# A gated feed-forward loop gets a new order on five engines, a third PSUM bank for each up product, and a cast shared by two engines

## What was changed

Every engine but TensorE gets a new order, written as one `row_block` per tile and unrolled. Each up product has three banks instead of two. The maxima of `h` are taken over two slices at once. Of rounded `h`, ScalarE casts columns 0 to 1023 and VectorE the rest. ScalarE now runs the plane tanh before the last SiLU of the tile, and GpSimd runs `sum_planes(n)` before `h_norm(n)`. GpSimd's norms have fewer instructions, and `xc`, `mv` and the row scales have more buffers. TensorE's own order stays. The core of the diff:

```diff
+        NUP = 3
+        psA, psB, psO, psX = core.bank[0:3], core.bank[3:6], core.bank[6], core.bank[7]
...
-            for n in range(NT):
-                h_turn(n, n % 2)
+            def row_block(n):
+
+                if n >= 1:
+                    h_turn(n - 1, (n - 1) % 2)
...
+                if n >= 2:
+                    turn_n(n - 2)
                 if n + 2 < NT:
                     sp.wait_ge(s["plane_sub"], n + 1)
                     load_planes(n + 2, n % 2)
-                if n == 1:
-                    sp.wait_ge(s["bias_made"], 1)
...
+            def product(n, k):
+
+                p, i = n % 2, NSL * n + k
+                dve.wait_ge(s["sil"], i + 1)
+                dve.wait_ge(s["b_mm"], i + 1)
+                dve.tensor_tensor(h[:, p, k * SL:(k + 1) * SL], sil[:, k % 2, :], psB[i % NUP][:], ALU.mult).then_inc(s["h"], 1)
+
+            def h_maximum(n, half):
+
+                p = n % 2
+                dve.wait_ge(s["h"], NSL * n + 2 * half + 2)
+                dve.tensor_reduce(hmax[:, p, half:half + 1], h[:, p, 2 * half * SL:2 * (half + 1) * SL], AX.X, ALU.max,
                                   apply_absolute_value=True).then_inc(s["hmax"], 1)
...
-                dve.tensor_scalar(hq[:], h[:, p, :], -ROUND, None, ALU.add).then_inc(s["hq"], 1)
+                dve.tensor_scalar(hq[:, 2 * SL:], h[:, p, 2 * SL:], -ROUND, None, ALU.add).then_inc(s["hq"], 1)
...
+            def row_block(n):
+
+                p = n % 2
+                if n >= 1:
+                    product(n - 1, 3)
+                    h_maximum(n - 1, 1)
+                    h_sums(n - 1, 1 - p)
+                if n < NT:
+                    product(n, 0)
+                    if n + 3 < NT:
+                        statistics(n + 3)
+                    product(n, 1)
+                if n >= 1:
+                    h_scale(n - 1, 1 - p)
+                if n < NT:
+                    h_maximum(n, 0)
+                    product(n, 2)
+                    if n + 2 < NT:
+                        scale(n + 2)
+                if n >= 1:
+                    h_cast(n - 1, 1 - p)
+                if n >= 2:
+                    residual(n - 2, p)
...
-                fence(pool, s["pool_fence"])
-                b = sbb[:, p:p + 1]
...
+                hc.link(pool.tensor_scalar(he[:], hs[:], s_sq[:, q:q + 1], RMS_EPS, ALU.mult, ALU.add))
                 hc.link(pool.tensor_tensor(r3[:], he[:], core.neg_half[:, 0:1], ALU.pow))
...
-                pool.tensor_scalar(rb[:], r3[:], b, None, ALU.mult).then_inc(s["rb"], 1)
+                pool.tensor_scalar(rb[:], r3[:], sbb[:, q:q + 1], None, ALU.mult).then_inc(s["rb"], 1)
...
+            def row_block(n):
+
+                if n >= 1:
+                    h_norm(n - 1)
+                if n + 3 < NT:
+                    norm(n + 3)
+                if n < NT:
+                    sum_planes(n, n % 2)
+                if n == 1:
+                    bias_steps()
...
-            h_norm(0, 0)
-            norm(3)
...
-            with pool.Fori(1, NT // 2 - 1) as i:
-                h_norm(2 * i - 1, 1)
-                norm(2 * i + 2)
-                sum_planes(2 * i - 1, 1)
-                h_norm(2 * i, 0)
-                norm(2 * i + 3)
-                sum_planes(2 * i, 0)
...
+            for n in range(NT + 1):
+                row_block(n)
...
-            def silu(n, p, k):
...
+            def silu(n, k):
+                i, q = NSL * n + k, n % 4
...
+                wait_count(act, s["h"], i - 1)
+                wait_count(act, s["sq"], i - 1)
+                act.activation(sil[:, k % 2, :], psA[i % NUP][:], ACT.Silu, scale=sa[:, q:q + 1]).then_inc(s["sil"], 1)
...
+            def h_cast(n, p):
+                act.wait_ge(s["yh"], NSL * n + 2)
+                if n >= 1:
+                    act.wait_ge(s[f"hT{1 - p}"], 16 * ((n - 1) // 2 + 1))
+                act.activation(hq[:, 0:2 * SL], h[:, p, 0:2 * SL], ACT.Copy, bias=-ROUND).then_inc(s["hq_a"], 1)
...
+            def row_block(n):
+
+                if n >= 1:
+                    square(n - 1, 3)
+                if n < NT:
+                    silu(n, 0)
+                    silu(n, 1)
+                    square(n, 0)
+                    if n + 1 < NT:
+                        x_evac(n + 1, (n + 1) % 2)
+                    square(n, 1)
+                    silu(n, 2)
+                if n >= 1:
                     for q in range(NSL):
-                        h_round(prev, 1 - p, q)
-                square(n, p, 0)
-                silu(n, p, 1)
-                if nxt is not None:
-                    x_evac(nxt, 1 - p)
-                square(n, p, 1)
-                silu(n, p, 2)
-                if norm is not None:
-                    y_round(norm)
-                square(n, p, 2)
-                silu(n, p, 3)
-                square(n, p, 3)
+                        h_round(n - 1, (n - 1) % 2, q)
+                    h_cast(n - 1, (n - 1) % 2)
...
+                if n < NT:
+                    square(n, 2)
+                    if n + 2 < NT:
+                        y_round(n + 2)
+                    plane_tanh(n)
+                    silu(n, 3)
...
-            with act.Fori(1, NT // 2 - 1) as i:
-                body(2 * i, 0, 2 * i - 1, 2 * i + 1, 2 * i + 2)
-                plane_tanh(2 * i, i, 0)
-                body(2 * i + 1, 1, 2 * i, 2 * i + 2, 2 * i + 3)
-                plane_tanh(2 * i + 1, i, 1)
...
+            for n in range(NT + 1):
+                row_block(n)
...
+                i = NSL * n + k
...
-                wait_count(pe, s["sil"], NSL * n + k - 1)
+                wait_count(pe, s["sil"], i - NUP + 1)
                 for c in range(EC):
-                    mm = pe.matmul(psA[k % 2][:], xqT[:, p, c, :], w_up(0, k)[:, c, :], start=(c == 0), stop=(c == EC - 1))
+                    mm = pe.matmul(psA[i % NUP][:], xqT[:, p, c, :], w_up(0, k)[:, c, :], start=(c == 0), stop=(c == EC - 1))
...
-                wait_count(pe, s["h"], NSL * n + k - 1)
...
-                    mm = pe.matmul(psB[k % 2][:], xqT[:, p, c, :], w_up(1, k)[:, c, :], start=(c == 0), stop=(c == EC - 1))
+                    mm = pe.matmul(psB[i % NUP][:], xqT[:, p, c, :], w_up(1, k)[:, c, :], start=(c == 0), stop=(c == EC - 1))
```

More of the change, by code:

```diff
@@ L1071, in phase2 @@
         br, ba, bs = (sb(n, [P, EC]) for n in ("b_br", "b_ba", "b_bs"))
[L1073 to L1077, removed]
+        stats, mv = sb("f_stats", [P, 6]), sb("f_mv", [P, 2, 2])
+        veps, amax, ms, ms_eps, m, rm, cq = (sb("f_" + n, [P, 1]) for n in ("veps", "amax", "ms", "ms_eps", "m", "rm", "cq"))
+        rstd, r2 = sb("f_rstd", [P, 2]), sb("f_r2", [P, 2])
+        sa, sbb, s_sq = sb("f_sa", [P, 4]), sb("f_sb", [P, 4]), sb("f_s_sq", [P, 4])
+        xc, y = sb("f_xc", [P, 2, E]), sb("f_y", [P, E])
         xqT = sb("f_xqT", [P, 2, EC, P], BF16)
@@ L1082, in phase2 @@
         hT = sb("f_hT", [P, 2, FC, P], BF16)
-        hmax, hss = sb("f_hmax", [P, 2, NSL]), sb("f_hss", [P, 2, NSL])
-        hm, hs, hv, he, r3, rb, m3, rm3, c3 = (
-            sb("f_" + n, [P, 1]) for n in ("hm", "hs", "hv", "he", "r3", "rb", "m3", "rm3", "c3"))
+        hmax, hss = sb("f_hmax", [P, 2, 2]), sb("f_hss", [P, 2, NSL])
+        hm, hs, he, r3, rb, m3, rm3, c3 = (
+            sb("f_" + n, [P, 1]) for n in ("hm", "hs", "he", "r3", "rb", "m3", "rm3", "c3"))
         out_s = sb("f_out_s", [P, 2])
@@ L1091, in phase2 @@
         wsum = sb("plane_sum", [P, EC * E])
-        psA, psB, psO, psX = core.bank[0:4:2], core.bank[1:4:2], core.bank[6], core.bank[7]
-        names = ("chain h_chain hmax fence pool_chain pool_h_chain pool_fence mv xc r2 cq sab y x_tr x_ev a_mm b_mm sil h sq "
-                 "hs rb c3 yh hq hT0 hT1 o_mm res stored staged plane_in0 plane_in1 plane_th plane_sub plane_chain plane_sum plane_out fence_sp "
+        NUP = 3
+        psA, psB, psO, psX = core.bank[0:3], core.bank[3:6], core.bank[6], core.bank[7]
+        names = ("chain st_chain h_chain hmax fence pool_chain pool_h_chain pool_fence mv xc r2 cq sab y x_tr x_ev a_mm b_mm sil h sq "
+                 "hs rb c3 yh hq hq_a hT0 hT1 o_mm res stored staged plane_in0 plane_in1 plane_th plane_sub plane_chain plane_sum plane_out fence_sp "
                  "tail_sq tail_var tail_ln tail_exp tail w_up1 w_up2 w_up3 w_down vec_in bias_in mask_th small bias_clip bias_sign bias_made bias_out").split()
@@ L1141, in h_turn @@
                 sp.wait_ge(s["hq"], n + 1)
+                sp.wait_ge(s["hq_a"], n + 1)
                 sp.dma_start_transpose(hT[:, p], hq[:]).then_inc(s[f"hT{p}"], 16)
-            for n in range(NT):
-                h_turn(n, n % 2)
+            def row_block(n):
+                if n >= 1:
+                    h_turn(n - 1, (n - 1) % 2)
+                if n == 2:
+                    sp.wait_ge(s["bias_made"], 1)
+                    sp.dma_start(core.gb_d.rearrange("(p c) -> p c", c=EC), br[:]).then_inc(s["bias_out"], 16)
```

(170 more changed lines are left out.)

## The computation

```python
def activation_quant(x):
    scale = 127.0 / jnp.clip(jnp.max(jnp.abs(x), axis=-1, keepdims=True), EPS, None)
    return jnp.clip(jnp.round(x * scale), -128, 127) / scale
...
def bitlinear(x, w):          # w1, w2: (2048, 512); w3: (512, 2048)
    xn = rmsnorm(x)
    xq = xn + jax.lax.stop_gradient(activation_quant(xn) - xn)
    wq = w + jax.lax.stop_gradient(weight_quant(w) - w)
    return jnp.einsum('bsi,oi->bso', xq, wq)
...
h = jax.nn.silu(bitlinear(x, w1)) * bitlinear(x, w2)
return bitlinear(h, w3)
...
x = x + jnp.tanh(g_ffn[0]) * _L0_ffn_ref(_layernorm(x, axis=-1), L0_ffn_w1, L0_ffn_w2, L0_ffn_w3)
```

## Baseline

| what | us |
|---|---|
| device time, median of three | 1364.85 |
| the profiled execution, and its span | 1364.19, 1362.5 |
| FFN, first up product to last down product | 350.94 to 604.11 |
| 419.1 to 581.3 (162.20): busy PE, DVE, ACT, POOL | 128.90, 115.91, 108.74, 102.32 |
| 16 matmuls of one down product without a gap | 3.45 (579.32 to 582.77) |
| four transposes of the next tile | 0.60 |
| ACT, mean of one SiLU, square, round of a slice | 0.667, 0.622, 0.710 |
| ACT, mean of one `y_round` | 0.722 |
| DVE, mean of one product, one slice maximum | 0.683, 0.686 |

### Profiler output for the unedited kernel

The page is one execution under the profiler, slowest core; times in us unless marked ns, Lnnn a source line. Parts: engine busy times, 40 slices in busy tenths (PEclk is TensorE's granted clock), DMA queues, the critical chain, the costliest instruction groups (busy, mean ns, idle before and its releaser), DMA issues. The chain is left out here.

```text
span 1362.5 us, 22354 instructions
## 1 busy us (share of the span) xinstructions
PE 1204.3 (88%) x7097; PEld 936.8 (69%) x7114; DVE 924.1 (68%) x1834; ACT 757.9 (56%) x1768; POOL 627.7 (46%) x636
## 2 busy tenths in 40 slices
PE   3999999999577778747899999999999999999688
PEld 3788888888233333315678888888888888888466
DVE  6678888883667777637667666666666666675375
ACT  3787777763466676636545454554555545455221
POOL 4225888885566666513233333333333333333143
PEclk8999999999789999989999999999999999999989
DMA  6464445432835644430300101010010101000143
GB/s 208 150 227 140 143 160 178 147 110 70 186 70 152 176 128 91 103 103 36 109 24 17 55 8 54 23 54 23 15 47 15 54 23 54 23 16 8 39 132 123
DMA packets 112711, 119.10 MB, mean 87 GB/s; under 512 B 67073, under 2 KB 71169, under 8 KB 112385
## 3 DMA queue, kind: packets, MB, share of 16 engines
q1 hardware_dynamic: 112640, 118.21, 28.7%
HBM read 75.20 MB, written 28.31 MB: 76 GB/s over the span
## 5 line engine op out<-in xcount | busy, mean ns | idle before, releaser
L1876 ACT ACTIVATE pr<-bank,s_nbias,q_scale 128x256 f32<-128x256 f32 x256 | 141.0, 561 | 208.3 <-DVE s_nbias L1709 208.3
L1805 POOL TENSOR_TENSOR pr<-pr,p_rden 128x512 f32<-128x512 f32 x64 | 98.9, 1546 | 193.6 <-DVE p_rden L1713 193.6
L1801 POOL TENSOR_TENSOR q_scale<-q_me,neg_half 128x4 f32<-128x4 f32 x64 | 64.7, 1011 | 122.1 <-DVE q_me L1692 122.1
L1721 DVE TENSOR_TENSOR pT_lo<-bank,pT_hi 128x512 fp32r<-128x512 f32 x128 | 82.3, 684 | 51.3 <-ACT pT_hi L1885 49.6
L1794 POOL TENSOR_TENSOR q_sq<-q_raw 128x512 f32<-128x512 f32 x64 | 67.1, 1048 | 105.6 <-ACT q_raw L1864 105.6
L1713 DVE RECIPROCAL p_rden<-p_den 128x4 f32<-128x4 f32 x64 | 11.4, 178 | 152.0 <-ACT pr L1876 152.0
L438 DVE SCALAR_TENSOR_TENSOR D<-bank,D 128x384 f32<-128x384 f32 x128 | 70.2, 553 | 61.4 <-PE bank L961 53.0
L1937 PE MATMUL bank<-wo_hi,oT_hi 128*128 128x512 f32 x256 | 102.7, 401 | 9.3 <-DVE wo_lo L1658 7.1
L1937 PE MATMUL bank<-wq_hi,a_xT_hi 128*128 128x512 f32 x256 | 106.6, 416 | 1.7 <-DVE a_xT_lo L1677 1.7
L1937 PE MATMUL bank<-wo_hi,oT_lo 128*128 128x512 f32 x256 | 102.0, 399 | 0.0
L1937 PE MATMUL bank<-wo_lo,oT_hi 128*128 128x512 f32 x256 | 101.8, 398 | 0.0
(11 more groups left out here) (288 smaller groups left out, 3741.8 us busy)
## 6 DMA issues: line engine op xcount, KB each, us to landing
w_stage<-in_L_ffn_w SPq DMA_DIRECT2D x48, 512.0 KB, 3.9
w_int_scratch<-w_stage_int SPq DMA_DIRECT2D x24, 256.0 KB, 2.3
x_res<-in_x SPq DMA_DIRECT2D x8, 512.0 KB, 6.3
ctx_in<-in_ctx SPq DMA_DIRECT2D x8, 512.0 KB, 5.7
kT_scratch<-kT_out SPq DMA_DIRECT2D x8, 512.0 KB, 3.5
v_scratch<-v_out SPq DMA_DIRECT2D x8, 512.0 KB, 4.6
planes<-in_L_ffn_pweight SPq DMA_DIRECT2D x16, 256.0 KB, 3.8
planes<-in_L_ffn_nweight SPq DMA_DIRECT2D x16, 256.0 KB, 3.6
```

Of the source, the lines that this page charges most:

```text
L1721: dve.tensor_tensor(pT_lo[:, j, :], psP[j][:], pT_hi[:, j, :].bitcast(F32), ALU.subtract).then_inc(s["p_lo"], 1)
L1801: pool.tensor_tensor(q_scale[:, p, :], q_me[:], core.neg_half[:, 0:GH], ALU.pow).then_inc(s["q_rs"], 1)
L1805: pool.tensor_tensor(pr[:, GH // 2:], pr[:, GH // 2:], rden[:, GH // 2:].unsqueeze(2).to_broadcast([P, GH // 2, S]), ALU.mult).then_inc(s[ ...
L1876: last = act.activation(pr[:, h, :], psS[h // 2][:, (h % 2) * S:(h % 2 + 1) * S], ACT.Exp, bias=nbias[:, h:h + 1], scale=q_scale[:, p, h:h ...
```

## On the chip

The kernel now needs 2.9% less time.

The changed kernel takes 1324.85 us (median of four, 1324.67 to 1326.75) against 1365.03 us for the kernel before. The ratio is 0.9706, with a 95% interval of 0.969 to 0.9723: 40.2 us faster, outside the forecast range of 1328 to 1352. The profiled execution spans 1322.4 us. The title's five engines are four, SyncE (which issues the transfers), VectorE, GpSimd and ScalarE: TensorE keeps its order.

The account below looks back on a forecast made before the run. A new ring through GpSimd's plane sums was to set the FFN tile at 13.0 us, saving about 1.7 us a tile, 22 over 13 tiles. With about 2 from start and drain, 24 off 1364.85 gives 1341 us, range 1328 to 1352.

Parts of the forecast that it names:

- no engine was full: In the FFN before the change: a tile takes 14.75 us, while TensorE needs about 11.
- ScalarE's wait ahead of the rounds: Each FFN tile, ScalarE waits 1.6 us for the scale of h; SiLUs and squares would fill that wait.
- a ring through GpSimd's plane sums: Steady FFN tile: plane sums, norm, scale, rounds, cast, tanh, square and y_round add to 12.7 us, with handovers 13.0.
- The plane sums: On GpSimd, before the norm of h of the same tile: 4.5 us in the forecast ring.
- ScalarE's five steps: In the forecast ring: rounds 2.56 us, cast 1.04, tanh 1.04, square 0.62 and y_round 0.72.
- Norm, scale and handovers: In the forecast ring: norm and scale of h 2.2 us; handovers raise the whole from 12.7 to 13.0.
- ScalarE's own work would give 12 us a tile: The other way, if plane sums hide: ScalarE sets the FFN tile, kernel about 1328 us; no separate chance given.
- the third bank lets TensorE run on: In the FFN, TensorE stands because a bank is still to be multiplied; a third ends that; no separate size given.
- the shared cast moves as much off VectorE as it adds to ScalarE: Per FFN tile, ScalarE gains half a cast, about 1.04 us, and VectorE loses as much.
- TensorE needs about 11 us a tile: In the FFN: 48 matmuls at the gapless down product's rate (3.45 us for 16) and 0.6 of transposes.
- start and drain give about 2 us together: First tiles, which wait for weights, and the drain, with a split cast but a later norm: about 2 us saved together.

## Looking back

### Why the prediction was wrong in size and right in direction

The main cause is ScalarE's order. Before, ScalarE waited 3.9 us of each tile for two scales that other engines make; the new order puts the rounds of `h` (ScalarE's four instructions that scale and round it) later, so that SiLUs and squares of its own fill that time, and then ScalarE's own work and short waits for products set the pace. With the plane sums one tile late the kernel took 1322.71 us; with the rounds and the half cast put back behind the first SiLU as well, and VectorE's scale of `h` moved ahead of a product to serve them, it took 1369.56, and a tile 14.93 us instead of 11.77. That the new place alone would gain as much, without the rest of the change, was not tried.

- *That no engine was full and that ScalarE's wait ahead of the rounds would be filled:* right. Over 12 tiles (3 to 14) its waits fell from 60.1 us to 15.4; less the half casts that it gained (12.5 us) this makes 32.2 of the 32.6 us by which these tiles are shorter. But only the 1.6 us before the rounds were named. The larger wait, 2.3 us a tile for the scale of the next tile (27.5 us in 12 tiles), went to zero as well: VectorE now makes that scale before its cast instead of after it, and the rounds stand before ScalarE needs it. This was read from the two traces; that reorder alone was not tried. Kept together with the early rounds, it left a wait of 0.57 us a tile there, and nothing was gained.
- *That a ring through GpSimd's plane sums would set the tile at 13.0 us:* this is the step that failed. Over 13 tiles the 1.24 us by which that is above the 11.76 us measured are the 16 us that were missed. The ring (rounds, cast, square, `y_round` and tanh on ScalarE, then plane sums and the norm of `h` on GpSimd, its scale on VectorE, and the next rounds) is real, but it takes 11.46 us and hides under ScalarE's 11.76. With the plane sums made 1.38 us longer the tile became 12.84 us and the kernel 1343.2; with the plane sums out of the ring the tile stayed at 11.77. Three terms were too large. The plane sums took 3.55 us (498.26 to 501.81), not 4.5, since the weighted product in them no longer overlaps VectorE's cast and fell from 1.90 us to 1.04. ScalarE's five steps were added up by their durations, 5.98 us, but one begins before the one ahead of it is done: from the start of the rounds to the end of the tanh it is 5.67 (492.51 to 498.18). Norm, scale and handovers took 2.2 instead of 2.5. The Trainium skill, "ScalarE: Activation LUTs", section "What ACT_TABLE_LOAD costs", says that back-to-back ACTIVATEs overlap by about 93 ns. The trace agrees: the cast lasts 1.05 us and the square behind it starts 0.95 us after it did.
- *That otherwise ScalarE's own work would give 12 us a tile and about 1328 us:* this is the case that came, at 11.76 us (10.5 of work from start to start, where 11.2 were forecast by durations, and 1.24 of waits for products) and 1324.85. It was named as the less likely way, and the range ended at its 1328; the 0.24 us a tile between 12 and 11.76 are, over 13 tiles, the 3 us by which the time lies below it.
- *That the third bank lets TensorE run on:* it gains nothing. With two banks in the new order the kernel took 1325.42 us; three banks in the old order took 1367.2, against 1365.17 without. TensorE's waits for a bank were a consequence of a late ScalarE: with three banks in the old order they stayed as long in all (26.5 us in 120, 25.3 before), half of them now for another of its results.
- *That the shared cast moves as much off VectorE as it adds to ScalarE:* it is a loss. VectorE's cast fell from 1.60 us to 0.68, but undivided it would have fallen to 1.22, since it no longer overlaps the plane sums; ScalarE pays 0.94 us a tile and is the pacing engine. With the whole cast on VectorE the tile took 10.82 us and the kernel 1312.92.
- *That TensorE needs about 11 us a tile:* nearly right. With the whole cast on VectorE it keeps up at 10.82, without idle time; there the next product starts 0.43 us after the first transpose (481.19 to 481.62), where 0.60 had been put down for the transposes.
- *That start and drain give about 2 us together:* 4.6 gained in the first two tiles, 2.2 lost in the drain, 2.4 in all. Only the sum was forecast, not the parts. In the drain the last norm of `h` does stand behind a plane sum: its input is ready at 545.71 us and GpSimd takes it up at 546.83.

### What to carry to other kernels

Find the engine that paces and draw up its work and its waits before counting banks: a bank that is free too late can be the effect of that engine and not the cause. Fill its waits with its own independent work, and leave it no work that an engine with slack can do. In a ring that the change makes, price an instruction beside its new neighbours and not its old ones, count back-to-back instructions from start to start, and compare the ring with the pacing engine's own tile: when the two lie as close as here (13.0 against 12 in the forecast), both belong in the likely range.

### What the hardware showed that was not expected

VectorE's cast and GpSimd's sums of planes slow each other when they overlap. Before, the cast of 2048 columns took 1.60 us (median) and the weighted product beside it 1.90:

```profile
510.74 1.59 DVE L1223 TENSOR_SCALAR f_hq<-f_h 128x2048 bf16<-128x2048 f32 x1
511.33 1.90 POOL L1345 TENSOR_TENSOR planes<-planes,plane_w 128x512 f32<-128x512 f32 x1
```

Apart, the cast took 1.22 us (whole cast on VectorE, after the change) and the product 1.04. With the plane sums moved back beside the cast, one of only 1024 columns took 1.50 us, where it takes 0.68 alone:

```profile
482.53 1.27 POOL L1345 TENSOR_TENSOR planes<-planes 128x512 f32<-128x512 f32 x1
482.85 1.50 DVE L1236 TENSOR_SCALAR f_hq<-f_h 128x1024 bf16<-128x1024 f32 x1
483.88 1.37 POOL L1348 TENSOR_TENSOR planes<-planes,plane_w 128x512 f32<-128x512 f32 x1
```

The cast starts during the subtraction, which ends at 483.80. 0.68 us after that would be 484.48; the cast ends at 484.35. The product begins before the cast is done and is 0.33 us longer than alone. The engine that comes second waits, about as long as the first still has to go. The Trainium skill, "SBUF — State Buffer", section "Who interferes with whom", says this of a VectorE cast in a 2-port mode and a GpSimd instruction: whoever issues first gets the shared ports for the whole instruction and the other blocks. The trace agrees to within about 0.15 us.

Fewer instructions on GpSimd did not always mean less time. Its two passes over `xc`, 1.04 us each, became one instruction with both operations:

```profile
492.42 2.09 POOL L1326 TENSOR_SCALAR f_xc<-x_res,f_mv,f_rstd 128x512 f32<-128x512 f32 x1
```

It takes as long as the two did.
